# Two middle batch passes put into a hardware loop, and two pieces of TensorE filler moved, in a four-batch attention stage

**Trace summary.** One profiled execution on the slowest core, in us unless ns is written; L12 is line 12 of the kernel. 1 busy time (PEld: TensorE's weight loads), 2 busy tenths in 40 slices (PEclk: granted clock), 3 DMA queues, 4 the chain that ended last, 5 costly groups with the idle time before them and its releaser, 6 DMA issues. The chain is left out here.

```text
span 2210.7 us, 39410 instructions
## 1 busy us (share of the span) xinstructions
PE 1930.7 (87%) x11815; PEld 1448.7 (66%) x11816; DVE 1354.9 (61%) x3630; ACT 1079.2 (49%) x2250; POOL 1176.4 (53%) x1159
## 2 busy tenths in 40 slices
PE   4852999999689999999999999999999999965760
PEld 2541888888566677777777777777777777633650
DVE  6765434344367777657777757776757787553652
ACT  5321333333355556646656655655655555411760
POOL 3355223323216666536677736677736677731673
PEclk9755999999889999999999999999999999977995
DMA  9652233333332211112221112211112211123978
GB/s 332 221 198 83 46 52 50 50 52 49 78 90 54 54 52 56 47 28 56 64 63 45 42 27 59 56 47 49 42 32 58 57 40 47 28 96 107 207 133 258
DMA packets 206526, 177.26 MB, mean 80 GB/s; under 512 B 85506, under 2 KB 188503, under 8 KB 205728
## 3 DMA queue, kind: packets, MB, share of 16 engines
q1 hardware_dynamic: 175984, 142.97, 21.6%
q0 software_dynamic: 28656, 27.61, 8.3%
q10 hardware_dynamic: 1728, 4.73, 0.5%
HBM read 95.05 MB, written 80.72 MB: 80 GB/s over the span
## 5 line engine op out<-in xcount | busy, mean ns | idle before, releaser
L940 POOL TENSOR_TENSOR c_den_late<-c_den_late,c_p 128x512 f32<-128x512 f32 (+3 forms) x384 | 409.9, 1067 | 239.8 <-ACT c_p L1244 196.6
L1244 ACT ACTIVATE c_p<-PS 128x512 f32<-128x512 f32 (+3 forms) x768 | 343.2, 491 | 216.0 <-PE PS L2464 126.4
L2485 PE MATMUL PS<-c_p,c_vh 128*64 128x256 f32 (+1 forms) x2816 | 319.4, 347 | 0.0
L2433 PE MATMUL PS<-c_k,c_q 128*128 128x512 f32 (+2 forms) x768 | 289.0, 377 | 11.6 <-DVE c_max L1825 5.2
L2456 PE MATMUL PS<-c_q,c_k 128*128 128x512 f32 (+2 forms) x768 | 283.2, 372 | 1.8 <-DMA c_q<-c_mr 1.2
L2485 PEld LDWEIGHTS PS<-c_p,c_vh 128*64 128x64 f32 x2816 | 202.9, 136 | 101.4 <-issue 38.2
L876 POOL DMA_INDIRECT acc<-b_y,b_tok x71 | 110.5, 1557 | 278.6 <-ACT b_y L1118 252.6
L2457 PE MATMUL PS<-c_q,c_k 128*128 128x512 f32 (+2 forms) x768 | 258.7, 348 | 0.0
L1235 ACT ACTIVATE c_q<-PS 64x512 fp32r<-64x512 f32 x256 | 151.3, 591 | 206.3 <-PE PS L2420 184.0
L1832 DVE CUSTOM_DVE_ANT_0 PS<-PS,c_maskq,c_max 128x128 f32<-128x128 f32 (+3 forms) x256 | 143.1, 559 | 115.9 <-PE PS L2433 81.2
L1825 DVE TENSOR_REDUCE c_max<-PS 128x1 f32<-128x512 f32 x256 | 175.0, 683 | 55.8 <-PE PS L2433 53.4
(11 more groups left out here) (303 smaller groups left out, 4026.5 us busy)
## 6 DMA issues: line engine op xcount, KB each, us to landing
c_vh<-c_v SPq DMA_DIRECT2D x64, 256.0 KB
c_rrow<-rden SPq DMA_DIRECT2D x63, 256.0 KB
routed<-b_empty SPq DMA_DIRECT2D x32, 289.0 KB, 9.2
d_xe<-routed SPq DMA_DIRECT2D x32, 289.0 KB
b_xt<-routed SPq DMA_DIRECT2D x71, 130.0 KB
b_w12T<-in_w12T_dram SPq DMA_DIRECT2D x16, 512.0 KB, 13.6
acc<-X SPq DMA_DIRECT2D x16, 512.0 KB
X<-acc SPq DMA_DIRECT2D x16, 512.0 KB, 7.0
```

Source lines behind the costliest of these rows:

```text
L940: pool.tensor_tensor(den[:, off:], den[:, off:], p, ALU.add).then_inc(s_cPa, 1)
L1244: act.activation(c_p[:, P_AT[h][m]:P_AT[h][m] + WIDTH[m]], PS[:, ST_BANK[m % STB], skip:skip + WIDTH[m]], ACT.Exp, scale=ATT_SCALE).then_i ...
L2433: pe.matmul(PS[:, 2 + use[0], 0:max(w, 256)], c_q1[h][:, t * P:(t + 1) * P], c_k1[h][:, c * 512:c * 512 + max(w, 256)], start=True, stop=T ...
L2485: ins = pe.matmul(dst, c_vh[h][:, j, :], moving, start=(j == 0), stop=(t0 == 2 + a))
```

**Starting point.**

- median of three runs: 2208.61 us (2202.41 to 2212.5)
- profiled execution, its own time: 2212.5 us
- its span, instructions: 2210.7 us, 39410
- PE busy: 1930.7 us (87%), 11815 matmuls
- DVE busy: 1354.9 us (61%)
- ACT busy: 1079.2 us (49%)
- POOL busy: 1176.4 us (53%)
- instruction queues q8 and q14: 1.31 MB and 0.64 MB

**Task.**

```python
q = jnp.einsum('qdh,bcd->bhcq', Q, x) * sq
k = jnp.einsum('qdh,bcd->bhcq', K, x) * sq
v = jnp.einsum('vdh,bcd->bhcv', V, x) * sv
att = jnp.einsum('bhcq,bhCq->bhcC', q, k) / d_query
att = jnp.where(causal, att, -jnp.inf)
p = jax.nn.softmax(att, axis=-1)
y = jnp.einsum('bhcC,bhCv->bhcv', p, v)
z = jnp.einsum('dvh,bhcv->bcd', W, y) * (math.sqrt(d_embed / d_value) / num_heads)
```

**Patch.** On all five engines the passes of batches 1 and 2 become one hardware loop of two rounds (`Fori`), with the batch number in a register; batches 0 and 3 stay written out. Semaphore targets and some addresses in the loop are computed from the register. VectorE's step counter gets 91 steps for each round. Besides, on TensorE, in head 14 the group `outputs_of(0)` moves from ahead of `maxima(7)` to behind `maxima(8)`, and the first value tile of the next batch moves from ahead of `denominators` to behind it.

```diff
@@ -590,6 +590,7 @@
         FIRST_V_BANK = 6
         SHARED_BANK = (3, 0)
+        BATCH_STEPS = 91
...
@@ -761,8 +762,9 @@
             batch_operands(0, False, True)
-            for b in range(1, B):
-                batch_operands(b, True, b < B - 1)
+            with sp.Fori(0, B - 2) as i:
+                batch_operands(i + 1, True, True)
+            batch_operands(B - 1, True, False)
...
@@ -959,8 +961,9 @@
             batch_adds(0, False, True)
-            for b in range(1, B):
-                batch_adds(b, True, b < B - 1)
+            with pool.Fori(0, B - 2) as i:
+                batch_adds(i + 1, True, True)
+            batch_adds(B - 1, True, False)
...
@@ -1360,8 +1363,9 @@
             batch_exps(0, False, True)
-            for b in range(1, B):
-                batch_exps(b, True, b < B - 1)
+            with act.Fori(0, B - 2) as i:
+                batch_exps(i + 1, True, True)
+            batch_exps(B - 1, True, False)
...
@@ -2101,8 +2105,11 @@
             batch_steps(0, False, True)
-            for b in range(1, B):
-                batch_steps(b, True, b < B - 1)
+            with dve.Fori(0, B - 2) as i:
+                st.loop(i, B - 2, BATCH_STEPS)
+                batch_steps(i + 1, True, True)
+                st.end()
+            batch_steps(B - 1, True, False)
...
@@ -2398,9 +2405,9 @@
-            def values(batch, a, table, tiles=range(QT)):
-
-                for t in tiles:
+            def values(batch, a, table):
+
+                for t in range(QT):
                     r, turn = table[f"V{a * QT + t}"]
                     pe.wait_ge(s_turn[r], turn)
                     value_tile(2 + r, a, t)
...
@@ -2584,7 +2591,6 @@
                 if fetch:
                     transpose_x(b + 1, 0, table)
-                    outputs_of(0)
                     maxima(7)
                     denominators(H - 1, 1 - h)
                     maxima(8)
@@ -2598,7 +2604,7 @@
                         z_units(2, 3)
                     projections(2)
                     maxima(8)
-                    outputs_of(0)
+                outputs_of(0)
...
@@ -2662,11 +2668,9 @@
                 table = tables[NH]
-                if nxt:
-                    values(b + 1, 0, table, range(1))
                 denominators(b * NH + (NH - 1), 1)
                 if nxt:
-                    values(b + 1, 0, table, range(1, QT))
+                    values(b + 1, 0, table)
                     pe.wait_ge(s_cym, pair + 1)
...
@@ -2728,8 +2732,9 @@
             batch_products(0, False, True)
-            for b in range(1, B):
-                batch_products(b, True, b < B - 1)
+            with pe.Fori(0, B - 2) as i:
+                batch_products(i + 1, True, True)
+            batch_products(B - 1, True, False)
```

**Estimate beforehand.** TensorE was taken to bound the attention stage. Moves 6 us, register arithmetic 3 us and the jump 2 us summed to 11 us, on 2208.6 us giving 2220 us, range 2204 to 2243 us.

**Outcome.** Run time went up by 0.76%.

| | before | after |
|---|---|---|
| median | 2208.07 us (2202.41 to 2212.5, 4 runs) | 2223.93 us (2223.01 to 2226.9, 4 runs) |
| ratio, 95% interval | | 1.0076 (1.005 to 1.0101) |
| profiled execution, its span | 2212.5 us, 2210.7 us | 2218.13 us, 2216.3 us |
| instructions | 39410 | 42814 |

The kernel became 0.76% slower, 15.9 us by the medians. The profiled execution after the change took less than any of the four timed ones and the one before is the longest of its four, so their spans differ by 5.6 us only; what the change did is therefore read in the attention stage, where the traces repeat each other to a few hundredths of a us in most heads.

A forecast was written before the change was run, and what follows sets the result against it.

The forecast's parts named there:

- What bounds the stage: Attention stage: TensorE's matmuls are busy 288.04 to 288.30 of 290 us, so its waits add almost whole, other engines' gains nothing.
- Outputs moved away from behind the transposes: Behind the transposes of x, at each of three batch passages: TensorE idles, net loss about 1 us of 1.5.
- First value tile moved behind the denominators: At a batch's end, three times: TensorE idles about 1.0 us until ScalarE's copy of the outputs is done.
- The jump back: At the loop's one jump back over a very long body: 2 us.
- Register arithmetic: In the loop's 580 us of attention: mostly hidden behind matmuls, with less room than in a looped stage; 0.5%, 3 us.
- The strongest way to the other side: Whole kernel: free loop, moved outputs filling later maxima waits, less fetching; 2208 or 2200 us; chances 0.41 no change, 0.09 faster.

**Why the prediction was right in its time, and where one term was too small.**

**Outcome.** Forecast were 2220 us, in a range of 2204 to 2243 us, and slower as the likeliest; measured were 2223.93 us, a ratio of 1.0076 (1.005 to 1.0101). The forecast gave slower a chance of 0.50 only, in a wide range. The cause is in two parts that add. The two moves on TensorE alone made the kernel 0.32% slower (0.19 to 0.46%), the loop on all five engines alone 0.44% (0.30 to 0.58%); their sum is the 0.76% measured. By whole times these are parts of about the same size, 7 and 10 us, each to about 3 us. In the one trace of the kernel after the change the moves' places cost 10.8 us more and the loop's 6.0 us; there the clock fell behind the moves' gap in all three batches, with the moves alone in two of three. Both act because TensorE bounds the attention stage: its matmuls were busy 288.0 to 288.3 of every 290 us before, and 284.4 to 285.4 after.

**What bounds the stage: right.** The number of matmuls did not change, and the loss stands in TensorE's row as idle time and low clock: 15.0 us from the first to the last head of the stage.

**Outputs moved away from behind the transposes: right in kind, too small.** The forecast was that behind the transposes of x in head 14 TensorE would stand idle for the 1.5 us that a group of 14 output matmuls had filled, and lose 1 us net in each of three heads. It stood idle for 1.50 us in the first, and the idle time alone cost 1.27 us. What the forecast left out is the clock. Behind this idle time the granted clock fell to between 0.57 and 0.70 over 4 us in all three batches after the change (0.50, that is 1.2 GHz, over 2 us within each), and the head cost 2.71 to 3.15 us more. That it is the clock is shown twice. With the moves alone the same idle time, 1.50 to 1.52 us, stood in all three batches; the clock read 0.67, 1.00 and 0.57, and the head cost 2.83, 1.27 and 2.84 us more. And with 14 matmuls of unused product put into the gap the clock read 1.00 each time and the head cost 1.25, 1.26 and 1.28 us more, with more work done. The term was 3 us for three heads and measured 9.0 us, of which 0.7 us belongs to the loop. The Trainium skill, "TensorE: Matmul & The Clock Gate", in "What's actually happening", says that the gate follows how busy the array has been and knows half and full rate only. The traces agree: readings between the two, such as 0.67, are over stretches with a part at each level, and narrower ones within them read 0.50 and 1.00.

**First value tile moved behind the denominators: right.** Forecast were 1.0 us of idle time a passage, as ScalarE's copy of the outputs ends that much after them. TensorE waited 2.7 us for it in three passages, 0.87 us at the end of batch 1, and with the moves alone the passages cost 0.78 to 0.91 us more.

**The jump back: right, in size partly by luck.** Forecast were 2 us for the one jump over a long body, a size worked out from no row. TensorE stood idle for 1.68 us before the first scores of the next round, on nothing that the profile shows, and the passage from batch 1 to 2 cost 2.0 us over the two passages without a jump. It is TensorE's own: with its stream alone looped the idle time was 1.67 us, with the other four looped it was not there, and with a loop of one round, which never jumps back, the kernel took the same time as before (ratio 1.0, 0.9991 to 1.001). Nor is it the arithmetic at the start of a looped pass: with TensorE's stream alone looped, the passage into the first round cost 0.06 us more and the one into the second 2.07 us. TensorE's part of the instruction traffic rose by 7 packets of 16 KB in every kernel that looped TensorE over two rounds. At the jump two packets stand 3.0 to 3.6 us apart in each of the three, and nowhere else in the stage, in any of the kernels, do two stand less than 6 us apart; the rest of the seven are spread over the loop, whose passes execute more instructions. So a fetch of the body's head is the likely content of the idle time; that TensorE stood waiting for it is not shown. The Trainium skill, "Advanced Engine Details and Errata", section "ISA Cache", gives TensorE 128 KB for instructions, in lines of 16 KB. The packets here agree in size (1.43 MB in 87 of them), and no run here shows how much is held. The short loops of the stage of 8 experts showed no idle time in 120 us, so the price seems to go with the length of the body and not with the jump as such; a body of another length was not tried.

**Register arithmetic: near in size, but only in part on TensorE.** Forecast were 3 us in the 580 us of the loop, 0.5% of it, a share worked out from no row, and what other engines do was to count for nothing. The looped heads cost 2.04 and 1.29 us more, and 0.7 us more stand in head 14: 4.0 us. But with TensorE alone looped the heads other than 14 cost 1.04 and 0.60 us, and with the four others alone 1.00 and 2.04 us. In each of these kernels single heads stand out in which TensorE waits for a transfer, as it does here and there in kernels without a loop: 0.83 us after the change, 0.45 us with TensorE alone looped, 0.96 and 0.33 us with the others alone. Without them 2.5 us are left, and 1.2 us by TensorE's stream against 1.8 us by the others'. So more than half comes by way of the other engines. That it is the arithmetic was not shown: the looped streams also execute more instructions (1123 more on TensorE, 2281 on the others) and bring in more of them, and no run takes these apart.

**The strongest way to the other side** was that the loop would cost nothing, the moved outputs would fill other waits, and less fetching would help. None held as a whole: the loop cost 0.44% by itself, the moved group hid 0.2 us of its 1.5 us idle time, and the instruction queues carried more, 1.43 and 0.83 MB against 1.31 and 0.64 MB.

**Why the sum came out near.** Terms of 6 + 3 + 2 = 11 us were forecast. In the attention stage of the trace after the change stand: head 14 9.0 us, the passages 2.4 us without the jump, the jump 2.0 us, the looped heads 3.3 us, and -1.8 us in heads that the diff does not touch, 15.0 us together. Head 14 brought 6 us more than its term of 3 us: 0.8 us because the bare gap cost 1.27 and not 1.0 us in each, 0.7 us by the loop, and the rest, 4.5 us, by the clock; the other three terms were met within 0.6 us, if the loop's 0.7 us in head 14 are left out of the last. The 1.8 us that other heads gained brought the sum nearer by nothing that was forecast, so by luck. 1.4 us of them stand in the first head of the stage, which gained as much with the loop alone and in no other kernel; why is open. What stays open: by whole times the loop alone cost 9.7 us and by the heads of its trace 6.6 us, and one profile does not tell whether the difference is spread.

**What to carry to other kernels.**

Where TensorE is busy 99% of a stage, a piece of work that stands between a result and its user is worth more than the gap it fills: look in the trace at the granted clock behind the gap that would be left, since a gap of 1.5 us cost 1.3 us at the full clock and 2.8 us where the clock fell. If the order can't be kept, matmuls of unused product in the gap may keep the clock: here they did in three places of three, at no more than the gap's own cost. A hardware loop over a long body is not free on a saturated engine: here about 2 us for the jump and 1 to 2 us in each 327 us pass, more than half of the latter by way of the other engines.

**What the runs showed of the hardware that I had not expected.**

- The same gap, of 1.50 to 1.52 us in one kernel, was followed by a granted clock of 0.67, 1.00 and 0.57 in three batches. And behind the longer idle times at the jump, 1.68 us after the change and 2.05 us with the loop alone, it read 1.00 over 4 us. So the length of the gap alone did not decide. In the first head of the stage the clock read 1.00 behind an idle time of 1.18 us in the two kernels with all five engines looped and 0.60 to 0.62 behind one of 1.18 or 1.19 us in the six others; the head took 1.40 us longer there.
- A hardware loop of one round on TensorE, around the body of a whole batch, added three instructions and no time that the trace shows.
